# Adapter MoE layer on one core: rewritten gate, bias added by GpSimd, output banks opened by the mix, new order in the first, second and last pair

## The edit

The gate's small operations are replaced: the expert numbers, one of the two comparison masks and the route now lie in spare columns of the PSUM bank ps_hwt, the exponential is taken of one value (exp of second minus first), and the division is folded into the last product. POOL adds the bias to the loaded x (residual), ACT's seed is gone, and the first of the three mix matmuls opens its bank. Inside the loop the transpose of the first tile's weighted h moves from before the P3 product to its middle. Pair 0 loads the cond table ahead of B12 and B22 and bias, b and x later; pair 1 is unrolled with an order of its own, which takes T2, T1, T3 and NT4 later; in the last pair the second half of tile 1's R product is moved behind the others.

```diff
         ps_hwt = psum("ps_hwt")
+        ps_expert, ps_eq1, ps_route = (ps_hwt[:, P + j * E:P + (j + 1) * E] for j in range(3))
...
+            def residual(p, t):
+                pool.wait_ge(s_x_in[t], 16 * p + 16)
+                pool.tensor_tensor(o_sb[t][:], o_sb[t][:], bias[:], ALU.add).then_inc(s_res[t], 1)
...
             def step(p, last):                                  # POOL
                 a_rest(p, A21)
                 a_rest(p, A22)
...
                 s_rest(p, 4, raw[A12][:], s2_hi, s2_lo)
+                residual(p, 0)
                 if not last:
                     prepare(p + 1)
+                residual(p, 1)
...
             def exps(i):
-                act.wait_ge(s_neg_top, i + 1)
-                act.activation(e2[:], top[:, 0:2], ACT.Exp, bias=neg_top[:], accum_out=e_sum[:]).then_inc(s_e, 1)
+                act.wait_ge(s_top, i + 1)
+                act.activation(e[:], top[:, 0:1], ACT.Exp, bias=top[:, 1:2], scale=-1.0).then_inc(s_e, 1)
...
             def output(p, t, c):
-                dve.wait_ge(s_x_in[t], 16 * p + 16)
+                dve.wait_ge(s_res[t], p + 1)
...
-                dve.tensor_copy(h_sb[:], h).then_inc(s_h, 1)
+                dve.tensor_copy(h_sb[:, 0:ER // 2], h[:, 0:ER // 2]).then_inc(s_h, 1)
                 dve.max(top[:], logits).then_inc(s_top, 1)
                 dve.wait_ge(s_top, i + 1)
-                dve.tensor_scalar(neg_top[:], top[:, 0:1], -1.0, None, ALU.mult).then_inc(s_neg_top, 1)
+                dve.tensor_copy(h_sb[:, ER // 2:], h[:, ER // 2:]).then_inc(s_h, 1)
                 dve.max_index(top_at[:], top[:], logits).then_inc(s_top_at, 1)
                 dve.wait_ge(s_top_at, i + 1)
-                dve.tensor_copy(top_atf[:], top_at[:, 0:2]).then_inc(s_top_atf, 1)
+                for eq, j in ((eq0[:], 0), (ps_eq1, 1)):
+                    dve.tensor_tensor(eq, ps_expert, top_at[:, j:j + 1].to_broadcast([P, E]),
+                                      ALU.is_equal).then_inc(s_eq, 1)
...
-                dve.reciprocal(e_inv[:], e_sum[:]).then_inc(s_e_inv, 1)
+                dve.tensor_scalar(den[:], e[:], 1.0, None, ALU.add).then_inc(s_den, 1)
+                dve.wait_ge(s_eq, 2 * i + 2)
+                dve.scalar_tensor_tensor(ps_route, ps_eq1, e[:], eq0[:],
+                                         ALU.mult, ALU.add).then_inc(s_route, 1)
+                dve.wait_ge(s_den, i + 1)
+                dve.reciprocal(e_inv[:], den[:]).then_inc(s_e_inv, 1)
...
-                dve.tensor_scalar(w2[:], e2[:], e_inv[:], None, ALU.mult).then_inc(s_w2, 1)
-                for j in range(2):
-                    dve.tensor_scalar(pick[:, j, :], expert[:], top_atf[:, j:j + 1], w2[:, j:j + 1],
-                                      ALU.is_equal, ALU.mult).then_inc(s_pick, 1)
-                dve.tensor_tensor(route[:], pick[:, 0, :], pick[:, 1, :], ALU.add).then_inc(s_route, 1)
-                dve.tensor_tensor(hw[:].rearrange("p (e r) -> p e r", e=E), h_sb[:].rearrange("p (e r) -> p e r", e=E),
-                                  route[:].unsqueeze(2).to_broadcast([P, E, RANK]), ALU.mult).then_inc(s_hw, 1)
+                dve.scalar_tensor_tensor(hw[:].rearrange("p (e r) -> p e r", e=E),
+                                         h_sb[:].rearrange("p (e r) -> p e r", e=E), e_inv[:],
+                                         ps_route.unsqueeze(2).to_broadcast([P, E, RANK]),
+                                         ALU.mult, ALU.mult).then_inc(s_hw, 1)
...
-            def mix_chunk(p, t, c):
+            def mix_chunk(p, t, c, opening=False):
                 pe.wait_ge(s_z_lo[t][c], p + 1)
                 pe.wait_ge(s_mix[t], p + 1)
-                pe.wait_ge(s_seed[c], 2 * p + t + 1)
+                if not opening:
+                    pe.wait_ge(s_out[1 - t][c], p + t)
                 for q, (m, z) in enumerate(((0, z_hi), (0, z_lo), (1, z_hi))):
                     mm = pe.matmul(ps_out[c][:, 0:width[c]], mix[t][:, m, :], z[t][:, cols(c)],
-                                   start=False, stop=(q == 2), skip_group_check=True)
+                                   start=(q == 0), stop=(q == 2))
...
                 strassen(ps_6, a_hi[A22], a_lo[A22], NT4, False).then_inc(s_p[4], 1)
-                turn_hw(2 * p)
                 pe.wait_ge(s_s_lo[4], p)
                 pe.wait_ge(s_z_sum[1, Q], p)
-                strassen(ps_5, s2_hi, s2_lo, B22, False).then_inc(s_p[3], 1)
+                strassen(ps_5, s2_hi, s2_lo, B22, False, lambda: turn_hw(2 * p)).then_inc(s_p[3], 1)
...
+            def first():                                        # PE, pair 1, its beginning
+                pe.wait_ge(s_a_lo[A11], 2)
+                strassen(ps_1, a_hi[A11], a_lo[A11], B11, True).then_inc(s_p[1], 1)
+                mix_chunk(0, 1, Q)
+                mix_chunk(0, 1, R)
+                pe.wait_ge(s_p1_out, 1)
+                pe.wait_ge(s_a_lo[A12], 2)
+                strassen(ps_1, a_hi[A12], a_lo[A12], B21, False).then_inc(s_p[2], 1)
+                turn_hw(1)
+                plain_r(ps_r, 0, 0, True, False)
...
+                plain_r(ps_r, 0, 1, False, True).then_inc(s_r_sum[0], 1)
+                mix_chunk(1, 0, L)
+                pe.wait_ge(s_t_lo[2], 1)
+                pe.wait_ge(s_s_lo[2], 1)
+                strassen(ps_6, s2_hi, s2_lo, T2, True).then_inc(s_p[6], 1)
...
-            pairs(pe, step)
+            pairs(pe, first, step)
             p = PAIRS - 1
+            plain_r(ps_r, 1, 1, False, True).then_inc(s_r_sum[1], 1)
+            turn_hw(2 * p + 1)
             mix_chunk(p, 1, Q)
-            mix_chunk(p, 1, R)
-            turn_hw(2 * p + 1)
             pe.wait_ge(s_hwt_lo, 2 * p + 2)
+            lora(1, L)
             lora(1, Q)
+            mix_chunk(p, 1, R)
             lora(1, R)
-            lora(1, L)
```

More of the change, by code:

```diff
@@ L171, in adaln_ffn @@
         s_x_in = [sem(f"x_in{t}") for t in range(2)]
-        s_seed = [sem(f"out{c}_seeded") for c in range(3)]
-        s_bias_clear = sem("bias_clear")
-        s_opened = sem("out_banks_opened")
+        s_res = [sem(f"residual{t}_ready") for t in range(2)]
         s_mix_half = [sem(f"mix{t}_half_ready") for t in range(2)]
@@ L206, in as_f32, with pairs @@
             return tile.bitcast(F32)
-        def pairs(engine, step):
-            with engine.Fori(1, PAIRS - 1) as p:
+        def pairs(engine, first, step):
+            first()
+            with engine.Fori(2, PAIRS - 1) as p:
                 step(p, False)
@@ L251, in _, with step @@
             load_w("B21")
-            for c in range(3):
-                sp.dma_start(bias[:, at[c]:at[c] + BASE_COLS[c]],
-                             b_base[:, base(c)].to_broadcast([P, BASE_COLS[c]])).then_inc(s_bias_in, 16)
+            for b in range(2):
+                sp.dma_start(table_raw[b * C:(b + 1) * C], cond_w).then_inc(s_table_in, 16)
             load_w("B12")
             load_w("B22")
[L257 to L262, removed]
+            for j in (A11, A21, A22):
                 sp.wait_ge(s_a_lo[j], 1)
                 load_raw(1, j)
-            def step(p, last):
+            sp.dma_start(bias[:], b_base.to_broadcast([P, O])).then_inc(s_bias_in, 16)
+            sp.dma_start(b_raw[:], b_t).then_inc(s_b_in, 16)
+            load_x(0, 0)
+            sp.wait_ge(s_a_lo[A12], 1)
+            load_raw(1, A12)
+            load_x(0, 1)
+            def step(p, last, first=False):
+                if first:
+                    sp.wait_ge(s_a_lo[A11], 2)
+                elif not last:
+                    sp.wait_ge(s_s_sum[2], p)
                 if not last:
-                    sp.wait_ge(s_s_sum[2], p)
                     load_raw(p + 1, A11)
@@ L283, in step @@
                 load_x(p, 1)
-            pairs(sp, step)
-            for t, c in ((0, L), (0, R), (0, Q), (1, Q), (1, R), (1, L)):
+            pairs(sp, lambda: step(1, False, True), step)
+            for t, c in ((0, L), (0, R), (0, Q), (1, L), (1, Q), (1, R)):
                 sp.wait_ge(s_out[t][c], PAIRS)
@@ L360, in prepare @@
                 s_rest(p, 1, s1[:], s1_hi, s1_lo)
-            prepare(1)
+            sum_s3(1, True)
+            sum_s1(1, True)
+            sum_s2(1, True)
+            s_rest(1, 3, s3[:], s3_hi, s3_lo)
+            s_rest(1, 1, s1[:], s1_hi, s1_lo)
+            pool.wait_ge(s_bias_in, 16)
+            residual(0, 0)
+            a_rest(1, A11)
+            a_rest(1, A12)
+            sum_s4(1)
+            s_rest(1, 2, s2[:], s2_hi, s2_lo)
+            residual(0, 1)
             def step(p, last):
@@ L371, in step @@
                 s_rest(p, 4, raw[A12][:], s2_hi, s2_lo)
+                residual(p, 0)
                 if not last:
                     prepare(p + 1)
-            pairs(pool, step)
+                residual(p, 1)
+            pairs(pool, lambda: step(1, False), step)
         @block.scalar
@@ L380, in _ @@
             act.wait_ge(s_one, 1)
```

(192 more changed lines are left out.)

107 lines of the change are left out of this document (42 added, 65 removed).

## The program it belongs to

```python
# x: (128, 64, 1024) f32, cond: (128,) ints 0..15, weights: (16, 64, 64)
y = einsum('bct,bcd->bdt', x, weights[cond])            # a 64x64 mix of the channels of each batch
result = einsum('bnd,od->bno', y, W_base) + b_base      # 1024 -> 1024
logits = einsum('bnd,ed->bne', y, W_gate)               # 8 experts
top_p, top_i = top_k(softmax(logits), 2);  top_p /= sum(top_p)
route_w = sum(one_hot(top_i, 8) * top_p[..., None], axis=-2)
h  = einsum('bnd,erd->bner', y, A)                      # 8 experts, rank 16
delta = einsum('bner,eor->bno', h * route_w[..., None], B)
return x + result + delta
```

## Where the time went without the edit

| | us |
|---|---|
| median of 3 runs | 1004.57 (1004.4 to 1005.06) |
| the profiled execution, its own time | 1005.73 |
| its span in the profile | 1003.9 |
| PE busy | 957.7 (95%) |
| DVE busy | 612.8 (61%) |
| POOL busy | 536.2 (53%) |
| ACT busy | 385.5 (38%) |
| mean granted clock of PE | 0.987 of full speed |

### Profiler output for the unedited kernel

How to read it: one execution, slowest core, us unless ns; L and a number is a source line. 1 busy time by engine, 2 the same in 40 slices (tenths; PEclk the granted TensorE clock), 3 DMA queues, 4 the chain that set the end, 5 groups by cost and what they waited for, 6 DMA issues and landing times.

```text
span 1003.9 us, 17150 instructions
## 1 busy us (share of the span) xinstructions
PE 957.7 (95%) x5462; PEld 886.1 (88%) x5462; DVE 612.8 (61%) x1396; ACT 385.5 (38%) x879; POOL 536.2 (53%) x514
## 2 busy tenths in 40 slices
PE   8759999999999999999999999999999999999997
PEld 6658998998998998998998998998998998998997
DVE  4676755556755556755556755556755556755554
ACT  6343433333433333433333433333433333433331
POOL 2366555546555546555546555556555556555550
PEclk9879999999999999999999999999999999999998
DMA  9223223322223322233322233322233322233311
GB/s 298 80 95 106 84 104 115 125 104 92 86 104 115 125 104 93 85 104 115 125 104 92 86 104 115 125 104 91 87 104 115 125 104 89 88 104 115 125 63 64
DMA packets 41450, 107.10 MB, mean 107 GB/s; under 512 B 4449, under 2 KB 8674, under 8 KB 41442
## 3 DMA queue, kind: packets, MB, share of 16 engines
q1 hardware_dynamic: 41440, 107.01, 30.6%
q10 hardware_dynamic: 2, 0.00, 0.0%
HBM read 73.43 MB, written 33.55 MB: 107 GB/s over the span
## 4 chain that ended last, share of the span: by engine, by line
PE 77%; DVE 15%; issue 6%; ACT 1%; DMA 0%; POOL 0%; SPq 0%; DVEq 0%; ACTq 0%; POOLq 0%
PE ps L690 38%; PE ps_r L690 18%; PE ps_out L718 9%; PE ps_out L708 9%; DVE pick L595 5%; DVE z_sum L557 4%; DVE route L598 4%; DVE w L591 2%; PE ps L749 1%; DMA r_raw<-in_w_t 0%; ACT w_hi L401 0%; PE ps_r L749 0%; PE ps_hwt L714 0%; POOL a_lo L306 0%; PE ps L737 0%
## 5 line engine op out<-in xcount | busy, mean ns | idle before, releaser
L306 POOL TENSOR_TENSOR a_lo<-raw,a_hi 128x512 fp32r<-128x512 f32 x128 | 170.1, 1350 | 249.9 <-ACT a_hi L385 249.9
L690 PE MATMUL ps<-w_hi,s_hi 128*128 128x448 f32 x496 | 183.9, 371 | 8.9 <-DVE z_sum L557 8.9
L690 PE MATMUL ps<-w_lo,s_hi 128*128 128x448 f32 x496 | 182.6, 368 | 0.0
L690 PE MATMUL ps<-w_hi,s_lo 128*128 128x448 f32 x496 | 180.3, 363 | 0.0
L557 DVE TENSOR_TENSOR z_sum<-ps,z_sum 128x448 f32<-128x448 f32 x155 | 96.2, 621 | 119.2 <-PE ps L690 119.2
L570 DVE TENSOR_TENSOR o_sb<-ps_out,o_sb 128x448 f32<-128x448 f32 (+1 forms) x192 | 94.8, 507 | 83.3 <-PE ps_out L718 83.0
L690 PE MATMUL ps_r<-r_hi,a_lo 128*128 128x264 f32 x496 | 140.9, 284 | 0.0
L690 PE MATMUL ps_r<-r_hi,a_hi 128*128 128x264 f32 x496 | 140.9, 284 | 0.0
L690 PE MATMUL ps_r<-r_lo,a_hi 128*128 128x264 f32 x496 | 140.6, 283 | 0.0
L708 PE MATMUL ps_out<-z_hi,mix 128*128 128x448 f32 (+1 forms) x384 | 123.6, 342 | 17.7 <-ACT ps_out L413 11.9
L690 PE MATMUL ps<-w_hi,a_hi 128*128 128x448 f32 x372 | 139.1, 374 | 0.0
(11 more groups left out here) (98 smaller groups left out, 1881.5 us busy)
## 6 DMA issues: line engine op xcount, KB each, us to landing
raw<-in_x_t SPq DMA_DIRECT2D x128, 256.0 KB, 2.7
o_sb<-in_x SPq DMA_DIRECT2D x64, 512.0 KB, 3.8
out_x<-o_sb SPq DMA_DIRECT2D x62, 512.0 KB, 2.6
w_sum<-in_w_t SPq DMA_DIRECT2D x8, 448.0 KB, 8.5
r_raw<-in_w_t SPq DMA_DIRECT2D x4, 264.0 KB, 4.7
table_raw<-in_cond_w SPq DMA_DIRECT2D x2, 256.0 KB, 12.5
b_raw<-in_b_t SPq DMA_DIRECT2D x1, 512.0 KB, 14.6
out_x<-o_sb SPq DMA_DIRECT2D x2, 224.0 KB, 2.0
```

The source lines that it names most:

```text
L306: pool.tensor_tensor(a_lo[j][:], raw[j][:], as_f32(a_hi[j][:]), ALU.subtract).then_inc(s_a_lo[j], 1)
L690: mm = pe.matmul(bank[:, 0:w.shape[-1]], a[:, k, :], w[:, k, :], start=(opens and k == 0 and q == 0), stop=(closes and k == KH - 1 and q = ...
```

## Expected

PE was taken to bound the loop, busy 29.33 of 30.00 us; 1004.6 - 20 (loop) - 14 (start) - 2 (end) = 968.6 us, forecast as 968.5 us, between 958 and 982.

## On the chip

New time over old: 0.9563, so faster.

The changed kernel takes 960.39 us (median of 4 runs, 959.57 to 960.79), the kernel before beside it 1004.49 us (1002.5 to 1005.06): ratio 0.9563, 95% interval 0.9547 to 0.958, so 44 us or 4.4% faster. The spans in the profiles are 1003.9 and 959.0 us, 44.9 us apart.

A forecast was written before the change was run, and what follows sets the result against it.

The forecast's parts named there:

- One late gate: Loop: a late gate on DVE causes both PE waits in each of 30 pairs, 0.37 and 0.30 us; both should vanish.
- The loop's term, minus 20 us: Loop, 30 pairs: PE's waits for weighted h (11.1 us) and for the Strassen sum (8.9 us) both vanish.
- The transpose half a product later: Loop: the transpose of weighted h gets half a product more of time, helping its 11.1 us wait vanish.
- PSUM operands: Gate on DVE: 8-column steps between SBUF tiles are held up by POOL (2.45 against 0.48 us); PSUM operands avoid this.
- The start, minus 14 us: First pairs: earlier table load, no seeds and pair 1 unrolled recover some three quarters of 19 us lost.
- the end, minus 2 us: Last pair: the seed wait is dropped and other work covers the last R product, saving 2 us.
- the 10.0 us that PE waited there for the copied bias: Start: PE loses 10.0 us to the seed, which stands behind DVE's and ACT's work for the weight sums.
- POOL's added work: Loop: residual adds cost POOL an estimated 5 us a pair on top of 16.66 in 30, off PE's path.

## Review

### Why the prediction was right, and where it was not

The time fell by 44 us (1004.5 to 960.4 us), where 36 us had been forecast with 968.5 us; the direction and the range (958 to 982 us) held. **The main cause of the gain is that the gate on DVE no longer ends late in each loop pair: the new gate put alone into the kernel before took it from 1003.1 to 967.2 us, 36 of the 44 us, and cut a pair from 30.13 to 28.99 us.** How much it counts for depends on the rest: with the old gate put back into the changed kernel, the time rose by 22 us only (to 982.0 us), 11.1 us of it in the loop. By the timelines POOL starts its work beside the gate 0.8 us earlier there, as ACT no longer copies the bias, and leaves a gap in which the old masks ran in 0.48 us instead of 2.45, so the old gate let the next sum begin 4.0 us behind the first one instead of 5.4 us. That the copies are the reason was not tried alone.

**One late gate was behind both waits of PE in the loop.** The prediction read this from two waits of 0.37 and 0.30 us in each pair and from mask operations that were slow only while POOL worked. It held: with the gate alone both waits went, though the transpose stood where it was. In the kernel before, the mask operations and the route of one pair ended 0.03 us behind POOL's operations (502.81 for 502.78 us, 504.06 for 504.03 us), and the route took 1.21 us instead of 0.17.

**The loop's term, minus 20 us, was too small; this is the step that failed in size.** It added up the idle times that the profile gives. Measured by the beginnings of pairs 2 and 31, the changed loop gave 28.9 us, and the gate alone 33.1 us (29 times 1.14). Two stops in a pair cost 1.14 us and not 0.67. These are PE's rows in one pair of the kernel before:

```profile
503.77 0.37 PE L690 MATMUL ps<-w_hi,a_lo 128*128 128x448 f32 x1
504.51 0.33 PE L714 MATMUL ps_hwt<-ident,hw 128*128 128x128 f32 x1 [0.37 <-DVE hw L601]
505.13 0.44 PE L690 MATMUL ps<-w_hi,s_hi 128*128 128x448 f32 x1 [0.30 <-DVE z_sum L557]
```

The follower of the first would start 0.20 us after it, as with the gate alone, but the transpose starts at 504.51 us: 0.54 us lost, where the row says 0.37, since it counts only from the modelled end of the matmul. Behind the transpose the product starts at 505.13 us, where without a wait it is 0.03 us (919.62 to 919.65 with the gate alone): 0.59 us lost, where the row says 0.30. The sum is 1.13 us.

**The transpose half a product later was named as a help. It is none by itself.** Alone it made the kernel slower, 1026.9 us for 1003.1, since the product still waited for the late sum (1.0 us in each pair) and the adapter's matmuls then waited for the turned h (0.4 us). The kernel with the gate alone has neither wait with the transpose in its old place.

**PSUM operands were given as the reason that the gate gets fast. For the durations this was right, for the time it was not needed.** With the second mask, the route and the expert numbers in SBUF tiles the route took 1.38 us on average instead of 0.23 us, held up by POOL, and the kernel took 960.5 us all the same. What counts is that few operations that can be held up stand one behind the other between the two sums. Without the stops the product in the kernel before would start at 504.00 us (505.13 less 1.13). The sum that it waits for takes 0.62 us and is followed 0.14 us later by the product, so it had to begin by 503.24 us, 4.3 us behind the first sum at 498.95 us. The old gate let it begin 5.4 us behind, at 504.37 us, which is 1.13 us late, the whole loss of a pair. The new gate takes 1.4 us there, and 2.3 us with its operands in SBUF: both are well inside 4.3 us.

**The start, minus 14 us, and the end, minus 2 us, were near.** Measured 12.5 and 3.5 us. Of the start's, 4.4 us belong to the gate, 2.8 us to the bias on POOL, the opened banks and the transpose together, 5.3 us to the new order of pairs 0 and 1; of the end's 3.5 us, 2.0 us to the new order of the last pair. The forecast gave none of the start to the gate. It took the 10.0 us that PE waited there for the copied bias at their face value, yet with the gate alone this wait was 5.9 us, and with the bias on POOL and the pairs in their old order PE waited for other things instead, 4.1 us for a low part from POOL and 3.1 us for the mix matrices. The figures go by the order in which the parts were added; they need not be the same in another order, as with the gate.

**POOL's added work was forecast to stay off PE's path, and it does in the loop.** POOL is busy 164 us more, which is 5.1 us a pair as forecast, and with its add narrowed to 8 of 1024 columns the loop kept its 29.14 us a pair.

**One loss was not forecast.** A pair of the changed loop is 0.15 us longer than with the gate alone, 4.2 us over 29 pairs. No wait makes it: the first product of a pair takes 2.45 us for 2.42 us with the gate alone, at a granted clock of 1.00 in both. By the starts of matmuls over three pairs, the mean step from one matmul of 448 columns to the next in the Strassen products is 0.2062 us for 0.2044, some 78 times in a pair, which makes up nearly all of it, while the step between matmuls of 264 columns stays at 0.121 us. It came in each kernel that has the bias on POOL and the banks opened by the mix, in the old orders as well, and it stays when POOL's add is narrow. Whether the opened banks, the missing seeds or the moved addresses of tiles are its cause was not tried and stays open.

### What to carry to other kernels

Where short operations of DVE between SBUF tiles form a chain beside a busy POOL, look at the shortest and the longest time of each, and lay them beside POOL's timeline: the old gate took 5.0 us from its reciprocal to hw beside a busy POOL (499.50 to 504.45) and 2.0 us in the last pair beside an idle one (995.02 to 997.00). Work out how late the chain may end before the bottleneck waits (here 4.3 us behind the first sum). Here the shorter chain was enough, and operands in PSUM added nothing to it. A step that pays nothing with a late gate, like the transpose half a product later, can even cost: try it alone. Take the worth of a wait on PE from the distance of matmul starts and the length of a repeated body, not from the idle row: here the rows gave 0.67 us of 1.14.

### What was not expected of the hardware

- An idle time of PE in the rows leaves out part of each stop: 0.54 and 0.59 us by the starts for 0.37 and 0.30 us in the rows.
- Operations of one column on DVE were not held up: the denominator of the gate's weights (den, 128x1) took 136 to 149 ns in all 64 cases of the kernel with its gate in SBUF, also at 503.55 us, where POOL was at work since 503.42 us, while its neighbour of 8 columns took up to 1.76 us.
- The hold-up seems to go the other way as well: POOL's low part of a sum took 1.68 us at 506.59 us of the changed kernel, where a DVE operation with its tensors in SBUF had begun at 506.47 us; without one it takes 1.29 us.
- The first product of a pair, 12 matmuls of 448 columns, took 2.42 to 2.43 us in the three kernels with bias copies by ACT and 2.45 to 2.46 us in the others, at full clock and without a wait, from a cause that stays open.
